# Attention scoring and a small dense head: layer 1 as four 64x64 tiles per unit in place of two 64x128 tiles

## Chip, cores and metric

One Trainium2 chip, all 8 NeuronCores. Each core runs the same program on its own eighth of the batch (512 of 4096 users), and no core talks to another. The metric is the device time of the slowest core, in microseconds (us).

## What is computed

For each user there are T = 200 clicked items and one news item, all vectors of D = 64 numbers in float32. An attention network gives each click a weight, the weighted clicks are summed, and a small dense network turns sum and news into one score:

```python
emb = concat([click, news - click, news], -1)      # 192 numbers per click
h = bn(emb)                                        # batch norm, folded into weights here
h = relu(h @ att_W1 + att_b1)                      # 192 -> 128   layer 1
h = relu(h @ att_W2 + att_b2)                      # 128 -> 64    layer 2
ai = sigmoid(h @ att_W3 + att_b3)                  # 64 -> 1      layer 3
user = sum(ai * click, over the 200 clicks)
x = bn(concat([user, news]))
x = leaky(x @ din_W1 + din_b1); x = leaky(x @ din_W2 + din_b2)
y = sigmoid(x @ f_W + f_b)
```

## The kernel before

Layer 1 is split by hand. The part of it that depends on the click is one matrix `wu` of 64x128 (the batch norm folded in); the part that depends on the news alone is the same for all 200 clicks of a user and is computed once, into a column `c` per user. So layer 1 is, for each user, `wu` (64 inputs, 128 features) times the user's clicks, and then a maximum with `-c` in place of the sum and relu (VectorE, line 620), or the sum and relu directly (ScalarE, line 348). Layer 2's bias is corrected to match (`g`).

**Units.** The 512 users are cut into 128 units n of 4 users. The clicks arrive transposed: partitions 0 to 63 hold the 64 numbers of the clicks of users 0 and 1 of the unit (400 columns, 200 per user), partitions 64 to 127 those of users 2 and 3. `wu` stands in both halves of the partitions. So h (0 or 1) names a half of the partitions and a pair of users.

**TensorE** has these steps per unit, in float32, where each matmul of the program is recorded as two matmuls and two weight loads:

- `first(n)`, lines 422 to 439: two matmuls (h = 0, 1), each of 64 rows, 128 output features and 400 columns. They use the upper and the lower half of the array's rows (the form `64*128`), so they run side by side, and write two different banks of `ps_x` through `x_bank(n, h)`. Each adds one to `l1_done`. Before them come waits: for the clicks (`x_first`, `x_loaded`), and for the readers of the same banks two units ago (`h1_dve_done`, `h1_act_done`).
- `second(n)`, lines 441 to 448: two matmuls of 128 rows, 64 features and 400 columns (form `128*64`, the two halves of the array's columns) from `h1` into `ps_y`.
- `third(n)`, lines 451 to 471, for two units together: matmuls of 128 rows and 32 columns of weights (form `128*32`, four of them side by side). For the first three blocks of 128 users they have 200 moving columns; for the four blocks of 32 users they have 50, and there are four times as many.
- `sum_up(s)`, lines 484 to 495: the weighted sum of the clicks by matmul for the four blocks of 32 users (the three big blocks are summed by VectorE, line 608).

**Order.** The order on TensorE is written out by hand, in rounds m: `first(2m)`, `first(2m+1)`, then `second(2m-2)`, `second(2m-1)`, and in every second round two `third` steps of two units each. Layer 1 of one round is thus followed by layer 2 of the units of the round before. I call the matmuls of one line in one round a group. `l1_done` is waited for by VectorE (line 620, `h1` for both halves, or for h = 0 alone), by ScalarE (line 348, h = 1 of every second unit from n = 36 on), and by SyncE, which loads clicks into a ring of six transfers of four units (line 280).

**Others.** VectorE makes `h1` (line 620) and multiplies and sums the clicks (line 608) in steps given out to the units beforehand (`sums_at`). ScalarE makes `h2` from `ps_y` (line 360). GpSimd prepares `picked` for `sum_up` (line 320). After the last unit the dense head runs (lines 527 to 550).

Of the kernel before, what the change touches and what calls it, by code (L numbers as in the profile page):

```python
# [62 lines left out]
def attention_head(nc, clicks_T, clicks_d, clicks_t, news_q, news_n, att_params, din_params, out, dims):  # L63
    B, T, D, F1, F2, ND1, ND2 = dims
    NH = ND1 // 2
    TOK = 2 * T
# [14 lines left out]
    X_RING, H1_RING, H2_RING, CHUNK_RING = 6, 6, 8, 4  # L81
# [65 lines left out]
    with ExitStack() as ctx:  # L147
        def sb(name, shape, dt=F32):
            return ctx.enter_context(nc.sbuf_tensor(name, shape, dt))
# [4 lines left out]
        def sem(name):  # L154
            return ctx.enter_context(nc.semaphore(name))
# [5 lines left out]
        xT = sb("xT", [P, X_RING, UCOLS])  # L161
# [25 lines left out]
        wu = sb("wu", [P, F1])  # L187
# [30 lines left out]
        l1_done = sem("l1_done")  # L218
# [14 lines left out]
        def wait(eng, sem_, n):  # L233

            if n > 0:
                eng.wait_ge(sem_, n)

        def by_act(n):

            return act_makes[n]  # L240

        def acts(n):

            return sum(act_makes[:n + 1])

        def x_bank(n, h):
            return ps_x[:, 2 * (n % 2) + h, 0:TOK]
# [159 lines left out]
        def _(pe):  # L407
# [6 lines left out]
            for j, w in enumerate((w1a, w1b, w1c)):  # L414
                mm = pe.matmul(ps_z[:, 0, 0:1], w[D:P, :], bn_b[D:P, j:j + 1], start=(j == 0), stop=(j == 2))  # L415
# [6 lines left out]
            def first(n):  # L422
                if n == 0:
                    pe.wait_ge(wu_ready, 1)

                u = n // UNIT
                if u == 0:
                    pe.wait_ge(x_first[n], 16)
                elif n % UNIT == 0:
                    pe.wait_ge(x_loaded[u % X_RING], 16 * (u // X_RING + (u % X_RING > 0)))  # L430

                wait(pe, h1_dve_done, n - 1)
                if n >= 2 and by_act(n - 2):
                    pe.wait_ge(h1_act_done, acts(n - 2))
                at = (n % UNIT) * TOK
                for h in range(2):
                    lanes = slice(h * D, (h + 1) * D)
                    pe.matmul(x_bank(n, h), wu[lanes, :], xT[lanes, u % X_RING, at:at + TOK], start=True, stop=True  # L438
                              ).then_inc(l1_done, 1)

            def second(n):
                pe.wait_ge(h1_dve_done, n + 1)
# [31 lines left out]

            pe.wait_ge(w3_done, 2)
            first(0)

            pe.wait_ge(neg_c_done, NEG_C_STEPS)
            by_half = neg_c[:].rearrange("p (n h e) -> p h n e", h=2, e=2)
            for h in range(2):  # L480
                mm = pe.matmul(ps_y[h * F2:(h + 1) * F2, 1, 0:B // 2], w2, by_half[:, h], start=True, stop=True)  # L481
# [16 lines left out]
            for m in range(NP + LAST_THIRD):  # L498
                for n in (2 * m, 2 * m + 1):
                    if 0 < n < NQ:  # L500
                        first(n)
                if m == 1:

                    pe.wait_ge(c_done, 1)
                    pe.wait_ge(g_done, 1)
                for n in (2 * m - 2, 2 * m - 1):
                    if 0 <= n < NQ:
                        second(n)
                for n in thirds_at[m]:
                    third(n)  # L510
                for s in BY_PE[:-1]:
                    if m == sum_up_at[s]:
                        sum_up(s)
                if m == HEAD_READY:

                    pe.wait_ge(din_params_loaded, 16)
                    for h in range(2):
                        mm = pe.matmul(ps_z[0:NH, 1, h:h + 1], wd1[:, h * NH:(h + 1) * NH], bn_b[:, 3:4], start=True, stop=True)
                    mm.then_inc(bias_mm, 1)
# [23 lines left out]
            for part, at in enumerate(HEAD_USERS):  # L543
                for h in range(2):
                    pe.wait_ge(d1_act, 2 * part + h + 1)
                    mm = pe.matmul(ps_x[0:ND2, 2 + part, at], wd2[:, h, :], d1v[:, h, at], start=(h == 0), stop=(h == 1))  # L546
# [169 lines left out]
```

## Time and profile before

| what | us |
|---|---|
| median of 3 runs (261.3 to 263.34) | 261.68 |
| the profiled execution | 264.24 |
| its span on the slowest core, from first to last instruction | 262.6 |
| shortest span of a core in it | 257.6 |
| TensorE busy in the span | 248.8 |
| VectorE busy | 166.9 |
| ScalarE busy | 135.8 |

The rows further down are from the profiled execution on the slowest core, core 6. PE is TensorE's matmuls and PEld its weight loads; DVE is VectorE, ACT ScalarE, POOL GpSimd. A duration of a matmul goes from its start to its modelled end in PSUM, so matmuls in a row overlap: the spacing of their starts is shorter than their duration. A row in order of time joins neighbours of one line into one entry.

### The profile page before, as it was taken

The numbers are of one execution on the slowest core, as the hardware profiler recorded it, in microseconds if no ns is written. First come the engines' busy times: TensorE is split into PE (matmuls) and PEld (weight loads), VectorE is DVE, ScalarE is ACT, GpSimd is POOL, SyncE is SP. The second block draws the span as 40 slices with busy tenths as digits, with TensorE's granted clock in tenths as the row PEclk, the third lists the DMA queues.
The fourth block names the chain that finished last, engine by engine and source line by source line (L and its number), as shares of the span: only waits on it lengthen the run. The fifth ranks groups of instructions, "written<-read, shape, count | busy, mean of one in ns | idle before, by whom it ended". The sixth has DMA issues, their size and how long they took to land.

```text
span 262.6 us, 7326 instructions; the slowest of 8 cores (257.6 to 262.6 us)
## 1 busy us (share of the span) xinstructions
PE 248.8 (95%) x2376; PEld 106.7 (41%) x2376; DVE 166.9 (64%) x540; ACT 135.8 (52%) x373; POOL 12.7 (5%) x12
## 2 busy tenths in 40 slices
PE   6799899999999999999999999999999899999774
PEld 2333343443334444343334334343444344464541
DVE  2464655555557777888578777777588996932021
ACT  2115244443376666566666656666666474646222
POOL 0000000000000000000000000000003004040400
PEclk9689999999999999999999999999999999999985
DMA  6998179999989786716698777369828330000000
GB/s 141 300 334 284 80 269 316 291 322 340 345 269 353 201 278 245 280 50 231 234 338 282 256 248 251 127 245 326 284 44 360 125 127 4 2 2 6 2 2 0
DMA packets 9622, 53.80 MB, mean 205 GB/s; under 512 B 1073, under 2 KB 1713, under 8 KB 9074
## 3 DMA queue, kind: packets, MB, share of 16 engines
q1 hardware_dynamic: 9586, 53.34, 60.5%
q8 instruction: 21, 0.34, 0.6%
q14 instruction: 15, 0.12, 0.1%
HBM read 53.33 MB, written 0.00 MB: 203 GB/s over the span
## 4 chain that ended last, share of the span: by engine, by line
PE 90%; DVE 2%; issue 2%; ACT 2%; DMA 1%; ACTq 0%; DVEq 0%
PE ps_x L438 37%; PE ps_y L447 36%; PE ps_z L470 10%; PE ps_z L494 3%; DVE h L620 1%; DMA pa<-att_params 1%; PE ps_x L546 1%; PE ps_y L420 1%; PE ps_y L533 1%; PE ps_y L550 1%; PE ps_x L527 1%; ACT h L360 1%; ACT L330 0%; PE ps_y L481 0%; PE ps_z L415 0%
## 5 line engine op out<-in xcount | busy, mean ns | idle before, releaser
L620 DVE TENSOR_TENSOR h<-ps_x,neg_c 128x800 f32<-128x800 f32 (+1 forms) x128 | 105.9, 838 | 63.6 <-PE ps_x L438 62.0
L360 ACT ACTIVATE h<-ps_y,g 128x200 f32<-128x200 f32 x256 | 90.6, 423 | 75.9 <-PE ps_y L447 75.8
L438 PE MATMUL ps_x<-xT,wu 64*128 64x400 f32 x512 | 106.2, 529 | 3.0 <-DVE h L620 2.9
L447 PE MATMUL ps_y<-h,pa 128*64 128x400 f32 x512 | 100.1, 512 | 0.0
L438 PEld LDWEIGHTS ps_x<-xT,wu 64*128 64x128 f32 x512 | 45.0, 188 | 53.2 <-issue 38.8
L608 DVE SCALAR_TENSOR_TENSOR weighted<-chunk,att 128x200 f32<-128x200 f32 x192 | 63.1, 371 | 0.3 <-issue 0.3
L447 PEld LDWEIGHTS ps_y<-h,pa 128*64 128x64 f32 x512 | 31.1, 136 | 60.4 <-issue 60.3
L348 ACT ACTIVATE h<-ps_x,c 128x200 f32<-128x200 f32 x92 | 34.2, 423 | 23.9 <-PE ps_x L438 23.9
L470 PE MATMUL ps_z<-h,w_slide 128*32 128x50 f32 (+1 forms) x896 | 28.8, 265 | 0.6 <-ACT h L360 0.6
L470 PEld LDWEIGHTS ps_z<-h,w_slide 128*32 128x32 f32 x896 | 16.3, 109 | 22.6 <-issue 20.6
L320 POOL TENSOR_TENSOR picked<-pd,att 128x800 f32<-128x800 f32 x8 | 12.5, 1562 | 234.8 <-ACT att L367 234.2
L608 DVE DVE_READ_ACCUMULATOR weighted<-chunk,att 128x1 f32 x192 | 15.6, 81 | 0.0
L643 DVE SCALAR_TENSOR_TENSOR h<-h 100x480 f32<-100x480 f32 (+1 forms) x4 | 1.7, 425 | 13.1 <-ACT h L392 13.0
L494 PE MATMUL ps_z<-x_pe,picked 128*32 128x64 f32 x400 | 6.8, 220 | 0.6 <-issue 0.5
L494 PEld LDWEIGHTS ps_z<-x_pe,picked 128*32 128x32 f32 x400 | 6.1, 110 | 1.5 <-issue 1.5
L411 PE MATMUL ps_x<-h 128*128 128x512 f32 x6 | 4.4, 887 | 1.9 <-DVE wn L563 1.9
L340 ACT ACTIVATE user<-ps_z 128x64 f32<-128x64 f32 x4 | 0.9, 223 | 5.5 <-PE ps_z L494 5.5
L330 ACT ACT_TABLE_LOAD x1 | 1.3, 1283 | 4.6 <-DVE bn_v L567 4.6
L546 PE MATMUL ps_x<-h,pd 100*80 100x480 f32 (+1 forms) x8 | 3.5, 602 | 0.0
L334 ACT ACTIVATE c<-ps_y,c 128x512 f32<-128x512 f32 x1 | 0.7, 687 | 5.3 <-PE ps_y L420 5.3
L411 PEld LDWEIGHTS ps_x<-h 128*128 128x128 f32 x6 | 1.7, 304 | 3.7 <-issue 3.7
L367 ACT ACTIVATE att<-ps_z,pa 128x50 f32<-128x50 f32 (+1 forms) x7 | 2.5, 356 | 1.1 <-PE ps_z L470 0.8
(53 smaller groups left out, 29.1 us busy)
## 6 DMA issues: line engine op xcount, KB each, us to landing
xT<-clicks_T SPq DMA_DIRECT2D x31, 800.0 KB, 6.3
chunk<-clicks_d SPq DMA_DIRECT2D x24, 800.0 KB, 7.2
x_pe<-clicks_t SPq DMA_DIRECT2D x4, 1600.0 KB, 12.0
xT<-clicks_T SPq DMA_DIRECT2D x4, 200.0 KB, 5.7
pd<-din_params SPq DMA_DIRECT2D x1, 262.5 KB, 9.7
newsT<-news_q SPq DMA_DIRECT2D x1, 256.0 KB, 5.2
pa<-att_params SPq DMA_DIRECT2D x1, 234.0 KB, 3.1
catT<-news_n SPq DMA_DIRECT2D x1, 128.0 KB, 9.8
```

What stands on the lines that cost most here:

```text
L320: nc.gpsimd.tensor_tensor(picked[:, k, :].rearrange("p (t u) -> p t u", u=USERS_MM), sel[USERS_MM].unsqueeze(1).to_broadcast([P, TOK_MM, U ...
L348: ins = act.activation(h1[:, n % H1_RING, at:at + T], x_bank(n, 1)[:, e * T:(e + 1) * T], ACT.Relu, bias=c[:, QUAD * n + 2 + e:QUAD * n + ...
L360: ins = act.activation(h2[:, k % H2_RING, e * T:(e + 1) * T], ps_y[:, k % 2, e * T:(e + 1) * T], ACT.Relu, bias=g[:, 2 * k + e:2 * k + e + 1])
L411: pe.matmul(ps_x[:, 3, :], warm[:, 0:P], warm, start=True, stop=True)
L420: pe.matmul(ps_y[:, 0, :], wn[:], newsT[:], start=True, stop=True).then_inc(c_mm, 1)
L438: pe.matmul(x_bank(n, h), wu[lanes, :], xT[lanes, u % X_RING, at:at + TOK], start=True, stop=True).then_inc(l1_done, 1)
L447: mm = pe.matmul(ps_y[h * F2:(h + 1) * F2, n % 2, 0:TOK], w2, h1[:, n % H1_RING, h * TOK:(h + 1) * TOK], start=True, stop=True)
L470: mm = pe.matmul(ps_z[32 * q:32 * q + 32, s % 2, 0:tp], w3_slide[:, 30 - at:62 - at], h2[:, (n + i) % H2_RING, e * T + part * tp:e * T + ( ...
L494: mm = pe.matmul(sums_by_pe(s)[32 * q:32 * q + 32, :], picked[:, k, at:at + USERS_MM], x_pe[:, i, t * D:(t + 1) * D], start=(t < 4), stop= ...
L546: mm = pe.matmul(ps_x[0:ND2, 2 + part, at], wd2[:, h, :], d1v[:, h, at], start=(h == 0), stop=(h == 1))
L608: dve.scalar_tensor_tensor(weighted[:, d % 2, :], chunk[:, k % CHUNK_RING, at:at + T], 1.0, att_of(s), ALU.mult, ALU.mult, accum_out=user[ ...
L620: dve.tensor_tensor(h1[:, n % H1_RING, 0:hs * TOK].rearrange("p (h e t) -> p h e t", h=hs, e=2), ps_x[:, 2 * (n % 2):2 * (n % 2) + hs, 0:T ...
```

## The change

`first(n)` issues four matmuls in place of two. For each half h of the partitions, the 128 features are taken in two halves f (0 to 63, 64 to 127), each a matmul of 64 rows, 64 features and 400 columns, that writes the same 64 partitions of the same bank as before. Each click column is so read twice. `l1_done` still rises by one per h, now with the second half's matmul. Nothing else is changed.

```diff
                 for h in range(2):
                     lanes = slice(h * D, (h + 1) * D)
-                    pe.matmul(x_bank(n, h), wu[lanes, :], xT[lanes, u % X_RING, at:at + TOK], start=True, stop=True
-                              ).then_inc(l1_done, 1)
+                    for f in (slice(0, F2), slice(F2, F1)):
+                        mm = pe.matmul(x_bank(n, h)[f, :], wu[lanes, f], xT[lanes, u % X_RING, at:at + TOK],
+                                       start=True, stop=True)
+                    mm.then_inc(l1_done, 1)
```

F1 is 128 and F2 is 64.

## Rows read from the trace of the kernel before

**Rows 1.** The page: busy time by engine, and the granted clock in 40 slices.

```profile
PE 248.8 (95%) x2376; PEld 106.7 (41%) x2376; DVE 166.9 (64%) x540; ACT 135.8 (52%) x373; POOL 12.7 (5%) x12
...
PEclk9689999999999999999999999999999999999985
```

**Rows 2.** Spans and mean granted clock of the cores: the slowest core.

```profile
core 6: 262.6 us, clock 0.971
```

**Rows 3.** The page: the chain that ended last, by engine and by line.

```profile
PE 90%; DVE 2%; issue 2%; ACT 2%; DMA 1%; ACTq 0%; DVEq 0%
PE ps_x L438 37%; PE ps_y L447 36%; PE ps_z L470 10%; PE ps_z L494 3%; DVE h L620 1%; DMA pa<-att_params 1%; PE ps_x L546 1%; PE ps_y L420 1%; PE ps_y L533 1%; PE ps_y L550 1%; PE ps_x L527 1%; ACT h L360 1%; ACT L330 0%; PE ps_y L481 0%; PE ps_z L415 0%
```

**Rows 4.** Groups by line, shapes kept apart: busy us, mean ns, idle before.

```profile
L438 PE MATMUL ps_x<-xT,wu 64*128 64x400 f32 x512 | 106.2, 529 | 3.0 <-DVE h L620 2.9
L447 PE MATMUL ps_y<-h,pa 128*64 128x400 f32 x512 | 100.1, 512 | 0.0
L470 PE MATMUL ps_z<-h,w_slide 128*32 128x200 f32 x384 | 21.3, 339 | 0.0
```

**Rows 5.** TensorE in order of time: start, duration, line, form, count, idle before.

```profile
99.50 1.61 PE L438 MATMUL ps_x<-xT,wu 64*128 64x400 f32 x8
101.04 1.56 PE L447 MATMUL ps_y<-h,pa 128*64 128x400 f32 x8
102.53 0.89 PE L470 MATMUL ps_z<-h,w_slide 128*32 128x200 f32 x16
103.35 1.61 PE L438 MATMUL ps_x<-xT,wu 64*128 64x400 f32 x8
```

**Rows 6.** Line L438 from 99.49 to 99.93 us: count, min/median/max ns.

```profile
L438 PEld LDWEIGHTS ps_x<-xT,wu x4: 183/184/186, 99.5 to 99.6; 64*128 64x128 f32 x4
L438 PE MATMUL ps_x<-xT,wu x2: 600/600/600, 99.5 to 99.5; 64*128 64x400 f32 x2
```

**Rows 7.** Matmuls of three lines in short windows: count, min/median/max ns.

```profile
L438 PE MATMUL ps_x<-xT,wu x4: 496/496/496, 100.3 to 100.6; 64*128 64x400 f32 x4
...
L447 PE MATMUL ps_y<-h,pa x2: 550/550/550, 101.0 to 101.0; 128*64 128x400 f32 x2
...
L447 PE MATMUL ps_y<-h,pa x4: 499/499/499, 101.8 to 102.1; 128*64 128x400 f32 x4
...
L470 PE MATMUL ps_z<-h,w_slide x4: 357/358/358, 102.5 to 102.6; 128*32 128x200 f32 x4
...
L470 PE MATMUL ps_z<-h,w_slide x12: 332/333/334, 102.7 to 103.1; 128*32 128x200 f32 x12
```

**Rows 8.** TensorE in order of time, cut short: first matmuls of a group alone.

```profile
99.50 0.61 PE L438 MATMUL ps_x<-xT,wu 64*128 64x400 f32 x2
...
99.50 0.94 PE L438 MATMUL ps_x<-xT,wu 64*128 64x400 f32 x4
...
101.04 0.56 PE L447 MATMUL ps_y<-h,pa 128*64 128x400 f32 x2
...
102.53 0.38 PE L470 MATMUL ps_z<-h,w_slide 128*32 128x200 f32 x4
```

**Rows 9.** Who waited for whom over the span: us in total, times, longest.

```profile
DVE h L620 <- PE ps_x L438: 62.0, 54, 3.8
...
PE ps_x L438 <- DVE h L620: 2.9, 4, 1.3
```

**Rows 10.** A stretch: length, busy PE, PEld, DVE, ACT, POOL, clock, DMA share, GB/s.

```profile
80.00:110.00 30.00, 30.00 (x216) 11.99 (x216) 24.55 (x97) 18.88 (x53) 0.00 (x0) 1.00 0.78 262
```

**Rows 11.** TensorE in order of time, around 204 and 216 us.

```profile
203.43 0.94 PE L438 MATMUL ps_x<-xT,wu 64*128 64x400 f32 x4
205.68 0.94 PE L438 MATMUL ps_x<-xT,wu 64*128 64x400 f32 x4 [1.30 <-DVE h L620]
...
215.86 1.65 PE L494 MATMUL ps_z<-x_pe,picked 128*32 128x64 f32 x100
```

**Rows 12.** Weight loads of L447 in order of time.

```profile
101.43 0.14 PEld L447 LDWEIGHTS ps_y<-h,pa 128*64 128x64 f32 x2 [0.19 <-issue]
```

## The prediction

> **What bounds the kernel now.** I read the page's busy shares first. TensorE is busy for 248.8 of 262.6 us, VectorE for 166.9, ScalarE for 135.8 [rows 1]. The span is that of core 6, whose granted clock is 0.971 in the mean [rows 2]; the dips are at the start and at the end [rows 1], and in between the clock is full. Next the chain that ended last: 90% of it is TensorE, 37% line L438 (layer 1), 36% line L447 (layer 2), 10% line L470 [rows 3]. So what is taken off a group of L438 comes off the end, unless another engine's wait takes its place.
>
> Then the lines. L438 and L447 do the same amount: 512 matmuls of 400 columns, in each unit two tiles side by side. Yet L438 is busy for 106.2 us and L447 for 100.1 [rows 4]; 3.0 us of idle time stand beside L438 besides. In order of time the steady pattern shows it group by group: L438 starts at 99.50, L447 at 101.04, L470 at 102.53, L438 again at 103.35 [rows 5]. From start to start, a group of L438 takes 1.54 us, one of L447 1.49, one of L470 (16 matmuls of 200 columns) 0.82.
>
> **Where the 0.05 us are.** The first matmuls of a group of L438 last 600 ns [rows 6], the later ones 496 [rows 7]: 104 ns more. For L447 it is 550 against 499, 51 ns; for L470 358 against 333, 25 ns [rows 7]. The weights of the three lines are 128, 64 and 32 columns wide, and the extra time goes by that, whether 64 rows are loaded (L438) or 128 (L447). So I read it as the weight load of the first pass of a group, which nothing hides after the form of the array has changed; later loads are hidden. The rest of a group is the same for all: the first entry cut off alone is 0.61 us for L438 with one pass of two tiles, 0.94 with two passes, so a pass adds 0.33 [rows 8]; three such steps behind the first pass of 0.61 make 1.61 [rows 5]. The next group starts 0.07 before the modelled end of the one before: 99.50 + 1.61 - 101.04, 101.04 + 1.56 - 102.53, 102.53 + 0.89 - 103.35 all give 0.07 [rows 5]. That boundary price is the same for three different forms.
>
> **The change, part by part.**
>
> *The weight load at the start of a group.* The new tiles have 64 columns of weights. By L447 the uncovered load falls from 104 to 51 ns: -0.053 us per group. No row shows a tile of 64 rows and 64 columns, so the bounds: by the 32-column form (25 ns) it would be -0.079; above, the load doesn't shrink and it is 0. I take 0.053, the row with the same number of columns.
>
> *Twice the matmuls.* 512 matmuls and 512 weight loads are added, 8 of each per group. Streaming doesn't get longer if the four tiles run side by side: each tile streams the same 400 columns as before. L447 shows two halves of the columns side by side, L438 two halves of the rows, L470 four tiles at once. What four tiles cost over two is the stagger of their starts: in the first pass of L470 four tiles make an entry of 0.38 us with matmuls of 358 ns, so the last starts 0.02 behind the first; two tiles of L447 make 0.56 with 550 ns, 0.01 [rows 7, 8]. That is paid once per group, since each tile then goes on at its own step. I take +0.015 us per group; bounds 0 and 0.02 in the first pass (a cost in every pass is a rival below). Issuing is no limit: line L494 puts 100 matmuls with 100 loads through in 1.65 us [rows 11], 0.008 each; the new group has 16 and 16 for 1.5 us.
>
> *A group and the sum.* The new group: 1.54 - 0.053 + 0.015 = 1.50 to 1.51; from L447's side 1.49 + 0.015 = 1.51. I take 0.037 saved. How many: 504 of the 512 matmuls are in the 63 groups of rounds 1 to 63 (8 each), 8 in the two starts. 62 groups follow the steady pattern: 62 x 0.037 = 2.3 us. Where L438 restarts after a wait for VectorE (four times [rows 9]) and in the first groups, the uncovered load is paid again; some of it falls away too. I add 0.2: 2.5 us in all.
>
> *What could take it back.* VectorE and ScalarE work behind TensorE. TensorE waited for VectorE only 4 times, 2.9 us; VectorE waited for L438 54 times, 62.0 us [rows 9]. In the fullest stretch (80 to 110 us) VectorE is busy for 24.55 of 30 us [rows 10]; there a pair of rounds shrinks by 0.07 of 6.9 us, which takes its share from 82% to 83%. The longest wait, 1.30 us at 205.68 [rows 11], is started by VectorE's own work behind the same data, and moves forward with it. The second half's increment comes up to 0.015 late against the first half's, 0.05 early against before. Transfers: TensorE has no wait for a click transfer in the list of waits, and the transfer engines are 78% busy in that stretch [rows 10]; 1% more demand fits. The tail after 238 us has none of these matmuls and stays.
>
> The profiled execution is 264.24 us for its span of 262.6. 264.24 - 2.5 = 261.7; the median of the runs is 261.68, 0.990 of it, and 2.5 us off it is 259.2. **Forecast 259.2 us**, 1.0% less. A measurement of this kernel tells about 1% from no change, so the forecast lies on that very line.
>
> **A rule against the trace.** In the steady groups of L447 both tiles use all rows of the array, and their next weights load (101.43, 0.14 us [rows 12]) while the matmuls of 101.04 to 102.60 run without a gap [rows 5]. The Trainium skill ("TensorE: Matmul & The Clock Gate", Part 3, The mechanism) says that a weight load overlaps running matmuls only if its row group differs. By that rule L447 would show its loads in each pass, and the new pairs of tiles in one half of the rows would get in each other's way. The trace doesn't bear it out for L447; for the new form it is rival C's second ground.
>
> **The rivals.**
>
> *A. The boundary falls away too.* Before and after, L447 has 64 columns of weights; if TensorE only has to empty where the width of a column tile changes, 63 boundaries from L438 to L447 and 31 back from L447 to L438 get cheap. The last pass starts 0.33 x 3 + 0.10 = 1.10 us into the group of 1.54, so the next begins 0.44 later in place of 0.33: some 0.10 each, 9.4 us, and 250 us. For it: only the number of rows differs. Against: all three boundaries cost the same 0.07 overlap, also the one where rows stay at 128 and only columns change (L447 to L470). The Trainium skill ("TensorEngine Tiling (Array Packing)", Key Properties) has a change of tiling mode drain the engine, and 64x64 to 128x64 is such a change. 7%, with what only a part of it would give.
>
> *B. The saving doesn't reach the end.* VectorE's waits or the late stretches swallow it: 261.0 to 262. For it: in late rounds VectorE has little room (the 1.30 us). Against: 62.0 us of VectorE's own waiting. 9%.
>
> *C. The tiles of one half of the rows share something (slower).* Two column tiles now read the same 64 partitions at the same time, in the same half of the array. The gain is gone once each of the four passes takes 0.037 / 4 = 0.009 more; it is slower by 1% (2.6 us, 0.042 per group) from (0.037 + 0.042) / 4 = 0.020 more per pass on. If one of the two tiles' weight loads shows in each of three later passes, it is 3 x 0.05 = 0.15 per group more: 62 x 0.15 = 9.3 us, 268.5 us. If the two stream one after the other, a group is longer by 4 x 0.33 = 1.3 us: 64 groups, 84 us, 343 us. For it: no row has this form. Against: L447 and L470 run two and four column tiles of the same rows at full step, L438 two row tiles. 9% in all, 268.5 the likeliest of it.
>
> *D. No less load.* The first load of the group costs as long as now (104 ns) and the stagger is added: 262.6 us at most. 5%.
>
> **How the numbers follow.** The forecast's own case has 70%; with its bounds (-0.079 and no stagger: 62 x 0.079 = 4.9 us, 256.8; above, the half of it) it runs from 256.8 to 260.5, densest from 258.6 to 259.8. Within it, the 1% line is 259.06: near the middle: faster 0.37 and within 1% 0.33 (the places where a saving is likelier lost than added are on this side). A gives 0.07 to faster, B and D give 0.13 to within 1% and 0.01 to slower, C 0.01 to within 1% and 0.08 to slower. Faster 0.44, within 1% 0.47, slower 0.09. The range is 256.8 to 262.0: it holds the own case, B and most of D, and leaves out A and C.
>
> **What would show it.** Right: first matmuls of a group of L438 at about 550 ns, later at 496 to 499, four tiles per pass with a 0.02 us stagger, steps of 0.33 us, groups of 1.50 to 1.51 from start to start, L447's and L470's groups as before at 1.49 and 0.82, L438 busy near 104 us with 1,024 matmuls. Wrong: steps over 0.345 (C); first matmuls of 600 ns (D); L447 starting within 0.35 us of L438's last pass (A); groups of 1.51 but new or longer waits for VectorE or a transfer (B). A different spread of the clock's dips over the cores would move the time without any of this.

## The result, and the profile after

The changed kernel takes 260.84 us (median of 22 runs, 259.39 to 263.52), the kernel before 262.09 us in the same number of runs beside it (261.25 to 263.61). The ratio is 0.9955, 95% interval 0.9934 to 0.9977: 1.2 us less, and half of what was forecast. The forecast of 259.2 us was too low by 1.6 us. One of the 22 runs (263.52 us) lies over 1.5% above the fastest, counts as slow and isn't in the ratio. The slowest core's span in the profiled execution is 260.5 us.

The page of the changed kernel: busy times by engine, and the DMA queue that brings instructions (transfers, MB, share). Below it is the same queue in the kernel before.

```profile
PE 245.3 (94%) x2888; PEld 94.8 (36%) x2888; DVE 166.0 (64%) x540; ACT 135.8 (52%) x373; POOL 12.7 (5%) x12
...
q8 instruction: 25, 0.41, 0.6%
```

```profile
q8 instruction: 21, 0.34, 0.6%
```

The added 512 matmuls and 512 weight loads (2376 to 2888 each [rows 1]) bring 4 more transfers of instructions, 25 in place of 21, and 0.07 MB: one transfer of 16 KB for each 256 of the 1,024 added records. (A record is one instruction of an engine as the trace lists it.) That row turned out to be the one that mattered.

Groups by line (busy us, mean ns, idle before), to be held against [rows 4]:

```profile
L439 PE MATMUL ps_x<-xT,wu 64*64 64x400 f32 x1024 | 102.6, 513 | 2.9 <-DVE h L622 2.8
L449 PE MATMUL ps_y<-h,pa 128*64 128x400 f32 x512 | 100.1, 512 | 0.0
```

L439 (L438 before) has 1,024 matmuls and is busy for 102.6 us in place of 106.2; the row of layer 2 is the same. In order of time, and the first four matmuls of a group cut off alone (against [rows 5] and [rows 8]):

```profile
101.39 1.57 PE L439 MATMUL ps_x<-xT,wu 64*64 64x400 f32 x16
102.90 1.56 PE L449 MATMUL ps_y<-h,pa 128*64 128x400 f32 x8
104.39 1.64 PE L439 MATMUL ps_x<-xT,wu 64*64 64x400 f32 x16
...
101.39 0.57 PE L439 MATMUL ps_x<-xT,wu 64*64 64x400 f32 x4
```

The group now takes 102.90 - 101.39 = 1.51 us, with single starts read to the nanosecond 1.504 or 1.505 in 56 of the 63 rounds of this core, where the slowest core of the kernel before has 1.544 or 1.545 in 56: 0.040 us saved. The four first tiles make an entry of 0.57 us, two passes later nothing has piled up. (The entry at 104.39 is 1.64 long: four matmuls in its middle, started 105.12 to 105.14, last 518 to 547 ns, so part of the first load is paid a second time there.) The matmuls of L439 in the first pass and in the last:

```profile
L439 PE MATMUL ps_x<-xT,wu x4: 547/547/547, 101.4 to 101.4; 64*64 64x400 f32 x4
...
L439 PE MATMUL ps_x<-xT,wu x8: 496/496/496, 102.1 to 102.5; 64*64 64x400 f32 x8
```

The first matmuls take 547 ns (600 before [rows 6]), the later ones 496 as before [rows 7]. So the new tiles do what the forecast had them do. 63 groups at 0.040 would be 2.5 us. Here is where half of it went, on the slowest core of the changed kernel: the four times of `sum_up` (L496). TensorE in order of time:

```profile
212.66 1.43 PE L496 MATMUL ps_z<-x_pe,picked 128*32 128x64 f32 x86
215.48 0.42 PE L496 MATMUL ps_z<-x_pe,picked 128*32 128x64 f32 x14 [1.39 <-issue]
...
229.61 1.65 PE L496 MATMUL ps_z<-x_pe,picked 128*32 128x64 f32 x100
...
241.16 1.33 PE L496 MATMUL ps_z<-x_pe,picked 128*32 128x64 f32 x81
242.85 0.53 PE L496 MATMUL ps_z<-x_pe,picked 128*32 128x64 f32 x19 [0.36 <-issue]
...
247.57 1.44 PE L496 MATMUL ps_z<-x_pe,picked 128*32 128x64 f32 x88
249.51 0.42 PE L496 MATMUL ps_z<-x_pe,picked 128*32 128x64 f32 x12 [0.51 <-issue]
```

The first `sum_up` starts at 212.66, stops after 86 of its 100 matmuls, and goes on at 215.48: a gap of 1.39 us with the releaser "issue", that is, a wait for nothing that the profile shows. The third stops after 81 and the last after 88. In the kernel before, on core 1:

```profile
213.68 1.65 PE L494 MATMUL ps_z<-x_pe,picked 128*32 128x64 f32 x100
...
229.77 1.65 PE L494 MATMUL ps_z<-x_pe,picked 128*32 128x64 f32 x100
...
241.68 1.65 PE L494 MATMUL ps_z<-x_pe,picked 128*32 128x64 f32 x100
...
247.52 1.65 PE L494 MATMUL ps_z<-x_pe,picked 128*32 128x64 f32 x100
```

all four run through in 1.65 us. In that kernel the last one broke on 2 of the 8 cores by 0.73 us and on one by 0.18 (after 88 matmuls), the other three on none. In the changed kernel the first, the third and the last break on all 8 cores, each after the same matmul everywhere. The waits of the changed kernel: TensorE for VectorE, and the gaps in L496.

```profile
PE ps_x L439 <- DVE h L622: 2.8, 3, 1.5
...
PE ps_z L496 <- issue: 2.3, 3, 1.4
```

### The profile page after: what moved, and what is told of

It is laid out like the page before. It is cut to its first block, busy times and chain, and to the rows that moved or that the text cites. A ratio compares the mean times of both kernels' runs of the same rounds, so it can differ in the third digit from the quotient of the medians.

```text
span 260.5 us, 8350 instructions; the slowest of 8 cores (256.3 to 260.5 us)
## 1 busy us (share of the span) xinstructions
PE 245.3 (94%) x2888; PEld 94.8 (36%) x2888; DVE 166.0 (64%) x540; ACT 135.8 (52%) x373; POOL 12.7 (5%) x12
## 4 chain that ended last, share of the span: by engine, by line
PE 91%; issue 2%; ACT 2%; DVE 2%; DMA 1%; ACTq 0%; DVEq 0%
PE ps_x L439 37%; PE ps_y L449 36%; PE ps_z L472 10%; PE ps_z L496 3%; DMA pa<-att_params 1%; PE ps_x L548 1%; DVE h L622 1%; PE ps_y L420 1%; PE ps_y L535 1%; PE ps_y L552 1%; PE ps_x L529 1%; ACT h L360 1%; ACT L330 0%; PE ps_z L415 0%; ACT catT L386 0%
## 5 line engine op out<-in xcount | busy, mean ns | idle before, releaser
L439 PE MATMUL ps_x<-xT,wu 64*64 64x400 f32 x1024 | 102.6, 513 | 2.9 <-DVE h L622 2.8
L610 DVE SCALAR_TENSOR_TENSOR weighted<-chunk,att 128x200 f32<-128x200 f32 x192 | 62.4, 367 | 0.4 <-issue 0.4
L439 PEld LDWEIGHTS ps_x<-xT,wu 64*64 64x64 f32 x1024 | 33.5, 132 | 56.9 <-issue 55.9
L496 PE MATMUL ps_z<-x_pe,picked 128*32 128x64 f32 x400 | 7.2, 220 | 2.3 <-issue 2.3
L496 PEld LDWEIGHTS ps_z<-x_pe,picked 128*32 128x32 f32 x400 | 6.2, 110 | 3.5 <-issue 3.4
```

Source lines behind the costliest of these rows:

```text
L439: mm = pe.matmul(x_bank(n, h)[f, :], wu[lanes, f], xT[lanes, u % X_RING, at:at + TOK], start=True, stop=True)
L496: mm = pe.matmul(sums_by_pe(s)[32 * q:32 * q + 32, :], picked[:, k, at:at + USERS_MM], x_pe[:, i, t * D:(t + 1) * D], start=(t < 4), stop= ...
L610: dve.scalar_tensor_tensor(weighted[:, d % 2, :], chunk[:, k % CHUNK_RING, at:at + T], 1.0, att_of(s), ALU.mult, ALU.mult, accum_out=user[ ...
```

## The two theories

TensorE's records (matmuls, weight loads, and the waits, which the page doesn't count) are 5,377 in the kernel before and 6,401 in the changed one. Counted from the first, every one of these breaks lies at a number that leaves 187 or 188 when divided by 256: 4795 in the first `sum_up`, 6075 or 6076 in the third, 6331 in the last, 5307 in the kernel before. I call such a place a boundary. The change adds 8 records per unit: 928 by the first `sum_up`, which is 3 x 256 + 160, and 1,024 by the third and the last, which is 4 x 256. So in the third and the last the boundary lies where it lay before. In the first it has moved by 160 records: the one that was 77 records after its start now lies 83 ahead of it, in layer 3, and the next one 173 after it, which is behind matmul 86.

**Theory 1**: TensorE's instructions come in blocks of 256; `sum_up` with the 132 records of layer 3 ahead of it uses up more than a block in 2.5 us, and where a boundary lies late in that run the next block isn't there yet. **Theory 2**: the break is a wait for data or a collision, which arises because TensorE is earlier against GpSimd and the transfers.

The Trainium skill ("Advanced Engine Details and Errata", ISA Cache) has a sentence that I had not weighed: "Cache line size: 16KB → 256 instructions", and it says that there are only two such lines. The period of 256 and the 25 transfers of 16 KB agree with the first; the two lines are not tested by any run here.

## The experiments

Each was timed beside the kernel before. To see past the differences of single cores at the start, the table has, from each profile, the median over the 8 cores of stretches between starts on TensorE: from the third group of layer 2 to the first `sum_up`, the first `sum_up` from its first to its last start, from there to the second, and so on.

| kernel | to 1st | in 1st | to 2nd | in 2nd | to 3rd | in 3rd | to 4th | in 4th | sum | ratio of times |
|---|---|---|---|---|---|---|---|---|---|---|
| before | 192.03 | 1.43 | 14.78 | 1.43 | 10.77 | 1.43 | 4.41 | 1.43 | 227.88 | 1 |
| changed | 189.90 | 3.02 | 13.92 | 1.43 | 10.13 | 1.86 | 4.41 | 1.87 | 226.76 | 0.9955 |
| e1_four_96 | 190.29 | 1.60 | 14.50 | 1.43 | 10.90 | 1.44 | 4.41 | 1.51 | 226.42 | 0.9947 |
| e2_four_20 | 191.81 | 3.04 | 14.07 | 1.43 | 10.24 | 1.43 | 4.41 | 1.43 | 227.85 | 1.0004 |
| e3_pad35 | 190.02 | 1.43 | 14.67 | 1.68 | 10.22 | 1.43 | 4.41 | 1.43 | 225.23 | 0.9997 |
| e4_late_sum | 192.97 | 1.43 | 11.08 | 1.43 | 10.13 | 1.72 | 4.41 | 1.87 | 225.06 | 0.9912 |
| e5_late_two_tail | 193.02 | 1.43 | 11.14 | 1.43 | 10.21 | 1.43 | 5.14 | 1.43 | 225.60 | 0.9948 |
| e6_before_late | 195.13 | 1.43 | 11.19 | 1.43 | 10.48 | 1.44 | 4.41 | 1.65 | 227.27 | 0.9994 |
| e7_after_again | 190.09 | 3.16 | 13.92 | 1.43 | 10.13 | 1.72 | 4.41 | 1.87 | 226.54 | 0.9959 |

(The sum is the median of the cores' own sums, so it can differ from the sum of the columns. The ratio is the time of the slowest core against the kernel before. All the ratios are within 2% of 1; those whose interval lies below 1 are the changed kernel's, e1, e4, e5 and e7.)

**e1_four_96.** Four tiles in units 0 to 95, two after.

```diff
-                    for f in (slice(0, F2), slice(F2, F1)):
+                    for f in ((slice(0, F2), slice(F2, F1)) if n < 96 else (slice(0, F1),)):
```

> Four tiles only in units 0 to 95, two tiles in units 96 to 127. By then 8 x 96 = 768 = 3 x 256 records are added to TensorE's stream ahead of the first sum_up. Theory 1 (TensorE's instructions arrive in blocks of 256; the break after the 86th matmul of the first sum_up is a block that has not come yet): the block boundary lies where it lay before the change, the first sum_up runs through in 1.65 us with no break over 0.1, 46 groups save 0.040 each = 1.8 us, the ratio to the kernel before is about 0.993. Theory 2 (the break is a wait for data or a collision that comes from TensorE being earlier than GpSimd and the transfers): the break stays, 0.5 to 1.5 us, ratio 0.996 to 1.000.

Measured: ratio 0.9947 (95% interval 0.9925 to 0.9968). The long break after matmul 86 is gone on every core. But on 6 of 8 cores there is another, at the place to which the boundary went back: record 78, behind matmul 39, of 0.14 to 0.96 us. The worst, core 2:

```profile
211.44 0.76 PE L496 MATMUL ps_z<-x_pe,picked 128*32 128x64 f32 x39
212.94 1.09 PE L496 MATMUL ps_z<-x_pe,picked 128*32 128x64 f32 x61 [0.74 <-issue]
```

So the place is what theory 1 says, and its "no break over 0.1 us" was wrong: a boundary at this place costs nothing in the kernel before and up to 0.96 us here. Theory 2's break at the old place isn't there. With two tiles in the last 32 units the third `sum_up` breaks on 1 core and the last on 4, in place of 8 and 8. Of the 2.2 us that the four `sum_up`s get back against the changed kernel, 0.34 are left in the sum: 0.6 go into the wait for VectorE (14.50 against 13.92), 0.8 behind the second `sum_up`, where a boundary lies in layer 1 again (10.90 against 10.13), and 0.4 ahead of the first.

**e2_four_20.** The same edit with `n < 20`: TensorE is hardly faster, but has 160 records more.

> Four tiles only in units 0 to 19: 160 records added, 160 mod 256 as in the changed kernel at the first sum_up (928 = 3 x 256 + 160), while TensorE is hardly faster (8 groups, 0.3 us). Theory 1: the break appears, 1.4 to 1.7 us, after about the 86th matmul of the first sum_up; the later three sum_ups have theirs near the start or none; net +1.0 to +1.4 us, ratio 1.004 to 1.005. Theory 2: timing as before the change, no break, ratio 0.999.

Measured: ratio 1.0004, 0.9985 to 1.0023. The slowest core:

```profile
214.29 1.43 PE L496 MATMUL ps_z<-x_pe,picked 128*32 128x64 f32 x86
217.52 0.42 PE L496 MATMUL ps_z<-x_pe,picked 128*32 128x64 f32 x14 [1.80 <-issue]
```

The break is back after matmul 86, on all 8 cores, 1.33 to 2.02 us, in a kernel whose TensorE comes to that point within 0.3 us of the kernel before. That refutes theory 2, which needs a TensorE that is earlier. The time I expected (1.004) didn't come: the break costs 1.61 us in the table, and 14.78 - 14.07 = 0.71 and 10.77 - 10.24 = 0.53 come back behind it. Where from, the kernel before shows, just behind its first `sum_up`:

```profile
220.47 0.94 PE L438 MATMUL ps_x<-xT,wu 64*128 64x400 f32 x4
221.72 0.94 PE L438 MATMUL ps_x<-xT,wu 64*128 64x400 f32 x4 [0.30 <-DVE h L620]
222.59 1.56 PE L447 MATMUL ps_y<-h,pa 128*64 128x400 f32 x8
```

The group at 220.47 waits for VectorE in its middle; it takes 2.12 us in place of 1.54. A TensorE that has just stood for 1.6 us lets VectorE catch up, and this wait is gone in both kernels with the break. The 0.53 is a boundary: the kernel before has one in layer 1 right behind its second `sum_up`, where that group is longer by 0.28 to 0.84 us (0.56 in the median), and this one hasn't. On the slowest core the stop cost more, not less: from 218.6 to 222.0 us its granted clock was 0.50 (the lower of the two levels, 1.2 GHz), and its stretch to the second `sum_up` took 15.71 us where the other seven cores took 14.07.

**e3_pad35.** The changed kernel with 140 records that do nothing, put where TensorE idles at the start.

```diff
+            for _ in range(35):
+                pe.matmul(ps_x[0:1, 3, 0:1], warm[:, 0:1], warm[:, 0:1], start=True, stop=True)
+
             pe.wait_ge(dve_step, 8)
```

> The changed kernel with 35 one-column matmuls (140 records) put behind the warm-up, where TensorE idles for about 1.9 us. Boundaries come 140 records earlier in every sum_up: after 33 records of the first, 110 of the second, 22 of the third, 37 of the last. Theory 1: all breaks go (1.6 in the first, 0.3 to 0.9 in the third, up to 0.5 in the last), ratio 0.9955 - 0.007 = 0.988 to 0.990, provided that the 35 matmuls fit in the idle time. Theory 2: the breaks stay, ratio 0.995 to 0.997.

Measured: ratio 0.9997, 0.9980 to 1.0014. The 35 matmuls (recorded as 70), and the first two times of `sum_up`:

```profile
7.14 1.89 PE L414 MATMUL ps_x<-h 128*1 128x1 f32 x70
...
216.16 1.65 PE L499 MATMUL ps_z<-x_pe,picked 128*32 128x64 f32 x100
...
232.27 0.98 PE L499 MATMUL ps_z<-x_pe,picked 128*32 128x64 f32 x55
233.45 0.87 PE L499 MATMUL ps_z<-x_pe,picked 128*32 128x64 f32 x45 [0.19 <-issue]
```

The breaks of the first and last are gone, on all cores; the third has at most 0.13 us, after record 22. The second, whole in all other kernels, now breaks on 7 of 8 cores after matmul 55, record 110, where the boundary was put. The sum of the table is 2.65 us below the kernel before, about the gain that was forecast for the tiles. The whole kernel doesn't show it. The padding doesn't fit: it runs for 1.89 us, the third group of layer 2 starts at the earliest at 22.4 us in place of 21.3, and only 1 in 100 readings of a core's mean clock is above 0.995 in its runs, against 1 in 4 for the kernel before. That the padding takes the clock away is argued, not tried. The fastest core is 1.5 us faster (256.3 against 257.8, medians of the runs), the slowest only 0.2 (260.1 against 260.3).

**e4_late_sum.** The changed kernel with the first `sum_up` one round later.

```diff
-    sum_up_at = {s: min(third_ends[s] + 4, NP + LAST_THIRD - 1) for s in BY_PE}
+    sum_up_at = {s: min(third_ends[s] + (5 if s == BY_PE[0] else 4), NP + LAST_THIRD - 1) for s in BY_PE}
```

> The changed kernel with the first sum_up one round later, in a round without layer 3, so that its 200 records no longer follow 132 records of layer 3 directly; the number of records in the stream is the same. Theory 1: some 3 us of slow work lie between the two block boundaries, the break in the first sum_up goes, those of the third and last stay; ratio 0.9955 - 0.006 = 0.989 to 0.990. A wait for a transfer or for GpSimd would be gone too, so this one tells a full-speed burst from nothing; if the break stays after the 86th matmul, theory 1 is wrong on what sets it.

Measured: 259.53 us, ratio 0.9912, 0.9891 to 0.9933. The slowest core:

```profile
212.46 0.92 PE L472 MATMUL ps_z<-h,w_slide 128*32 128x50 f32 x64
213.38 1.57 PE L439 MATMUL ps_x<-xT,wu 64*64 64x400 f32 x16
214.89 1.56 PE L449 MATMUL ps_y<-h,pa 128*64 128x400 f32 x8
216.38 1.65 PE L496 MATMUL ps_z<-x_pe,picked 128*32 128x64 f32 x100
```

A round of layers 1 and 2 now lies between layer 3 (212.46) and the `sum_up` (216.38), which runs through on all cores; the third still stops after matmul 81 on 7 of 8 cores. The boundary is at the same record of the stream and the stream is as long, but two things have changed with it: it lies 116 records after the start of the `sum_up` in place of 173, and TensorE takes 4.47 us from the boundary before to this one, where it would have needed some 1.8 without the break. The gain is a little smaller than I expected (0.989 to 0.990). This version is faster than both kernels, as far as its 6 runs tell: its interval ends at 0.9933, where that of the changed kernel begins (0.9934).

**e5_late_two_tail.** e4 with two tiles again for `n >= 122` (48 records fewer).

> The changed kernel with the first sum_up one round later and two tiles again in units 122 to 127 (48 records fewer). Theory 1 (blocks of 256 instructions): the boundaries of the third and the last sum_up move from 162 and 177 records after their start to 210 and 225, past their ends; no sum_up has a break. That gives 0.3 to 0.4 us in the third and 0.4 in the last and costs 3 groups x 0.04: 0.6 us less than the run with the late first sum_up alone (0.9912), ratio 0.988 to 0.990. If the breaks stay at the same matmul of the third and the last sum_up, theory 1 is wrong.

Measured: ratio 0.9948, 0.9915 to 0.9981, which I had wrong (0.988 to 0.990). Core 0, from the third `sum_up` to the last:

```profile
240.97 1.65 PE L496 MATMUL ps_z<-x_pe,picked 128*32 128x64 f32 x100
243.08 0.62 PE L529 MATMUL ps_x<-pd,user 128*64 128x128 f32 x4 [0.47 <-ACT user L340]
244.06 0.76 PE L529 MATMUL ps_x<-pd,user 128*64 128x128 f32 x8 [0.36 <-issue]
...
247.37 1.65 PE L496 MATMUL ps_z<-x_pe,picked 128*32 128x64 f32 x100
```

No `sum_up` breaks in itself any more, on any core. But the boundary didn't go away: it lies now in the dense head right behind the third `sum_up`, after 4 matmuls of L529, and the stretch to the fourth is 5.14 us in place of 4.41. That is one part of the miss. Another is the clock: in the profiled execution, on cores 2, 3 and 6 the granted clock fell to 0.50 behind this stop, for 3.4 to 6.8 us; they took 7.17 to 7.37 us to the fourth `sum_up`, the other five 4.71 to 5.14. Core 2, the slowest, in order of time, and two stretches of it (length, busy PE, PEld, DVE, ACT, POOL, clock, DMA share, GB/s):

```profile
243.65 0.76 PE L529 MATMUL ps_x<-pd,user 128*64 128x128 f32 x8 [0.88 <-issue]
245.21 3.49 PE L535 MATMUL ps_y<-catT,wd1s 128*100 128x480 f32 x4 [0.81 <-ACT catT L386]
248.63 2.92 PE L496 MATMUL ps_z<-x_pe,picked 128*32 128x64 f32 x100
...
225.00:242.00 17.00, 16.13 (x448) 9.27 (x444) 5.58 (x14) 9.46 (x28) 4.36 (x3) 1.00 0.02 3
248.00:251.00 3.00, 3.00 (x92) 2.37 (x95) 1.28 (x2) 0.66 (x1) 0.00 (x0) 0.50 0.00 0
```

No core of the kernel before, the changed kernel, e1, e3, e6 or e7 was granted less than 1.00 between 25 and 249 us. Besides e5's three, one core of e2 and one of e4 were, and all five within 1 to 3 us behind a stop. But the changed kernel's cores kept their clock through longer stops (1.6 us), so that the stop causes it is not shown. A boundary can be moved, and has to lie where TensorE is slow or waits anyhow.

**e6_before_late.** The kernel before with e4's edit alone.

> The kernel before with the first sum_up one round later: what the move is worth without the four tiles. Theory 1: the kernel before has no break in its first sum_up (1.43 us from first to last start in all cores), so the move gives only what it does to the wait for VectorE one round later (0.30 us, with the restart 0.5): ratio 0.998 to 1.000. Rival: the move itself is the gain of the late-sum run (a burst less in a full round), then 0.995 to 0.996 here too.

Measured: ratio 0.9994, 0.9972 to 1.0016; the table's sum is 0.6 us below the kernel before. The slowest core's first `sum_up`:

```profile
219.07 1.65 PE L494 MATMUL ps_z<-x_pe,picked 128*32 128x64 f32 x100
```

The move alone is worth nothing that the time shows. So e4's lead of 0.4% over the changed kernel comes with the removed break, and not with the move.

**e7_after_again.**

> The changed kernel unaltered, beside the others on the same chip: ratio 0.9955, breaks after the 86th matmul of the first sum_up in all cores, 1.4 to 1.7 us, and after the 81st of the third and the 88th of the last.

The changed kernel once more, beside e5 and e6. Measured: 0.9959, 0.9932 to 0.9986; the first `sum_up` breaks after matmul 86 on all cores, for 1.33 to 1.88 us. The third breaks on 5 of 8 cores only, the last on all, on two of them by 0.18 us.

## Why the prediction was wrong, point by point

- *The weight load at the start of a group*: right. 547 ns in place of 600, 0.053 us, the value taken from L447's row.
- *The stagger of four tiles*: right in kind; the group came out at 1.504, which leaves 0.013 for it (forecast 0.015, and 1.51 for the group). 0.040 saved per group against 0.037. Rivals A, C and D are refuted by the same rows: the boundaries between the lines overlap as before, the passes go on at their step, the first load shrank. (By single starts, the last matmul of a group of L438 or L439 is followed by the first of layer 2 after 0.426 us in both kernels.)
- *"Issuing is no limit"*: this is the step that failed. I took L494's 1.65 us for 100 pairs as proof that instructions come as fast as wanted. It proves that for a run of that length, with its block boundary where it lay. The term was put at nothing; it measured 1.59 us in the first `sum_up`, 0.43 in the third and 0.44 in the last (medians of the table), 2.5 us in all, as the next 16 KB weren't there. In the first, the added records moved the boundary, from 77 records after its start to 173. In the third and the last the boundary didn't move: the kernel before reached the same boundaries with the block just there or nearly so (no break and 3 cores with one), and with four tiles in the last units it came too late on all 8 cores. e1, which has two tiles there, is back at 1 and 4 cores. I named the instructions' rate and never their number: the row of instruction transfers stood on the page and was not read.
- *VectorE behind TensorE*: that it doesn't take the gain back was right for most of the kernel (three waits, 2.8 us, against four and 2.9 [rows 9]). I missed that it gives time back after a stop of TensorE: of the 2.5 us, some 0.6 return as the wait that is no longer there.
- *The sum*: up to the first `sum_up` the changed kernel gains 192.03 - 189.90 = 2.1 us, on the forecast's course. Then + 1.59, - 0.86, - 0.64, + 0.43, + 0.44: 1.1 us are left in the median core, 1.2 in the time of the slowest. By causes: 2.5 from the tiles, less 2.5 of stops, plus 0.58 of the wait for VectorE and 0.56 of the boundary behind the second `sum_up` (in layer 1), both of which went away. Without the long break (e3, e4) it is 2.65 and 2.8, of which 0.6 in e4 is what the move gives the kernel before too (e6).
- Rival B (the saving doesn't reach the end, 261 to 262) was the nearest (260.84 is just outside it), by a mechanism it didn't name: it blamed VectorE and the stretches late in the kernel.

**What is shown and what is not.** That the place of the breaks follows the count of instructions is shown by six kernels, whose breaks are where the sum of added and removed records puts them. That a break is the wait for the next block is shown by the transfers themselves. Around the break of the changed kernel's first `sum_up` on core 2, TensorE having passed the boundary before at 212.10 us, the stretches are (columns as in [rows 10]):

```profile
212.66:213.04 0.38, 0.38 (x38) 0.38 (x31) 0.38 (x3) 0.32 (x2) 0.00 (x0) 1.00 0.00 0
213.04:214.00 0.96, 0.96 (x74) 0.89 (x63) 0.17 (x2) 0.15 (x1) 0.61 (x1) 1.00 0.06 17
214.00:215.46 1.46, 0.09 (x5) 0.00 (x0) 0.00 (x0) 0.00 (x0) 1.32 (x2) 1.00 0.00 0
215.46:216.00 0.54, 0.52 (x18) 0.43 (x21) 0.00 (x0) 0.00 (x0) 0.54 (x1) 1.00 0.00 0
```

The only transfer of these 3.3 us is one of 16 KB in the instruction queue, from 213.06 to 213.98 (0.96 us at 17 GB/s is 16 KB). TensorE stops at 213.9 and goes on at 215.48, 1.5 us after the transfer has ended. In all nine profiles that queue has as many transfers as TensorE's stream has boundaries, and `sum_up` breaks by over 0.1 us 94 times: TensorE goes on 1.23 to 1.59 us after the end of that boundary's transfer (1.84 in one of the shortest, 0.13 us). The length of a break follows from when that transfer starts, how long it lasts (0.9 to 2.6 us, 0.96 in the middle), and how soon TensorE gets to the boundary. Times in us, over the 8 cores (a negative start is ahead of that boundary):

| `sum_up`, kernel | from the boundary before to this one | its transfer starts after the boundary before | break |
|---|---|---|---|
| first, before | 5.5 | 1.9 to 3.1 | none |
| first, changed | 3.4 to 3.7 | 0.9 to 1.0 | 1.6 to 1.9 |
| first, e1 | 5.5 to 6.5 | 1.8 to 3.7 | none on 2 cores, 0.14 to 0.96 |
| first, e4 | 4.5 | 0.8 to 1.0 | none |
| third, before | 2.5 | -0.3 to 0.2 | none |
| third, changed | 2.8 to 3.3 | 0.2 to 1.1 | 0.3 to 0.85 |
| last, before | 5.9, on 3 cores 6.1 to 6.7 | 0.8 to 0.9, on these 3.9 to 4.4 | none, on these 0.18 to 0.73 |
| last, changed | 6.1 to 6.7 | 3.8 to 3.9 | 0.18 to 0.73 |

What stays open is why the transfer starts early in one case and late in another, and so why the four tiles of the last units make it late for the third and the last `sum_up`.

## What to carry to other kernels

When a change adds instructions to an engine's stream, count them, and look where a dense run of short instructions (here 330 in 2.5 us) lies against the boundaries of 256; the row of instruction transfers on the page and gaps with the releaser "issue" in the middle of such a run tell it. A longer stream cost little here where TensorE was slow (in layers 1 and 2 before 200 us, 0.2 to 0.7 us at one boundary on some cores), and it shifts every later boundary. Keeping the tight run apart from the one before by a round of slow work (e4) paid here, padding (e3) and shortening the stream (e5) didn't. A per-group gain read from neighbouring forms (the load of 64 columns, the stagger) held to 0.003 us; what must be asked apart is what else in the kernel depends on the position in the stream.

## What the runs showed of the hardware that was not expected

- TensorE stops in the middle of a run where a block of 256 instructions ends, for up to 2.0 us (e2), and not at all at most of these boundaries. It goes on 1.2 to 1.6 us after the block's transfer has ended (1.84 once). The breaks of one place in the changed kernel come in steps: 0.30, 0.58 and 0.85 us in the third `sum_up`, 1.61 and 1.88 in the first, 0.18, 0.46 and 0.73 in the last, all some 0.275 apart.
- A stop of TensorE of 1.6 us cost 1.0 or less in the end, as VectorE's backlog shrank meanwhile (e2: 1.61 less 0.71 behind it).
- Behind a stop the granted clock fell to 0.50 for 3.4 to 6.8 us on one core of e2, one of e4 and three of e5, which cost them some 1.5 to 2.9 us more; other cores kept the full clock through longer stops.
- 35 one-column matmuls ahead of the first real one took 1.89 us; in that kernel's runs 1 in 100 readings of a core's mean clock was above 0.995, in the kernel before 1 in 4.
